# Idle matmuls at six more places, between the first and the second attention layer

**Profile.** The page is one execution under the profiler, slowest core; times in us unless marked ns, Lnnn a source line. Parts: engine busy times, 40 slices in busy tenths (PEclk is TensorE's granted clock), DMA queues, the critical chain, the costliest instruction groups (busy, mean ns, idle before and its releaser), DMA issues.

```text
span 229.1 us, 6123 instructions; the slowest of 8 cores (226.4 to 229.1 us)
## 1 busy us (share of the span) xinstructions
PE 195.4 (85%) x2388; PEld 131.8 (58%) x2388; DVE 146.7 (64%) x394; ACT 137.0 (60%) x286; POOL 47.5 (21%) x97
## 2 busy tenths in 40 slices
PE   0659998899998999898799899998978889887755
PEld 0559743565655665575577666666746664334633
DVE  3888649989988784445769795782535549702220
ACT  5673573887876666754253666679874551486242
POOL 6564000454401012000041030240332100000120
PEclk9995599999999999999589999999999999999997
DMA  4899621000000000000000000000000000000000
GB/s 89 55 378 269 201 74 33 4 5 1 4 3 1 4 6 4 0 3 0 1 4 1 4 4 4 3 4 3 1 3 0 0 3 0 4 2 3 0 1 11
DMA packets 7326, 6.78 MB, mean 30 GB/s; under 512 B 1837, under 2 KB 6274, under 8 KB 7298
## 3 DMA queue, kind: packets, MB, share of 16 engines
q1 hardware_dynamic: 7298, 6.40, 11.2%
HBM read 5.67 MB, written 0.07 MB: 25 GB/s over the span
## 4 chain that ended last, share of the span: by engine, by line
PE 63%; DVE 13%; ACT 8%; DMA 7%; issue 5%; SPq 2%; POOL 1%; DVEq 0%; ACTq 0%
PE o_acc L1180 12%; PE smax L1131 8%; PE st L1160 8%; DVE nmax L928 7%; PE spare L1300 7%; DMA wada<-in_wada 5%; PE spare L1347 4%; PE st L1220 4%; PE spare L1311 3%; PE spare L1113 3%; PE smax L1198 2%; PE spare L1227 2%; ACT probs L713 2%; DMA qx<-max_rows 2%; PE smax L1136 2%
## 5 line engine op out<-in xcount | busy, mean ns | idle before, releaser
L928 DVE TENSOR_REDUCE nmax<-smax 128x1 f32<-128x512 f32 (+3 forms) x144 | 78.0, 595 | 13.1 <-PE smax L1136 7.1
L713 ACT ACTIVATE probs<-st 128x512 f32<-128x512 f32 x120 | 65.0, 593 | 16.4 <-PE st L1160 11.5
L1131 PE MATMUL smax<-kx,qx 64*128 64x512 bf16 (+3 forms) x144 | 39.3, 353 | 4.4 <-DVE nmax L928 3.8
L1180 PE MATMUL o_acc<-probs,vx 128*9 128x128 f32 x960 | 38.1, 274 | 0.4 <-POOL probs L689 0.4
L1160 PE MATMUL st<-qx,kx 64*128 64x128 bf16 x416 | 31.7, 219 | 1.1 <-ACT probs L713 0.7
L660 POOL TENSOR_TENSOR rstd<-ve,minus_half 128x1 f32<-128x1 f32 (+1 forms) x17 | 10.4, 611 | 94.8 <-DVE ve L896 78.3
L1180 PEld LDWEIGHTS o_acc<-probs,vx 128*9 128x9 f32 x960 | 19.6, 89 | 9.7 <-issue 2.4
L1160 PEld LDWEIGHTS st<-qx,kx 64*128 64x128 bf16 x416 | 20.6, 95 | 7.7 <-ACT probs L713 3.9
L1131 PEld LDWEIGHTS smax<-kx,qx 64*128 64x128 bf16 x144 | 11.8, 93 | 21.1 <-DVE nmax L928 10.2
L759 ACT ACTIVATE kx<-spare,edge 128x512 bf16<-128x512 f32 (+1 forms) x19 | 12.6, 664 | 13.3 <-PE spare L1300 12.8
L1220 PE MATMUL st<-lay_k,ident 128*128 128x256 bf16 x126 | 19.5, 276 | 0.5 <-ACT probs L713 0.5
(11 more groups left out here) (139 smaller groups left out, 285.8 us busy)
## 6 DMA issues: line engine op xcount, KB each, us to landing
wada<-in_wada SPq DMA_DIRECT2D x3, 384.0 KB, 11.6
row<-in_row_vecs SPq DMA_DIRECT2D x1, 896.0 KB, 10.5
wqkv<-in_wqkv SPq DMA_DIRECT2D x3, 192.0 KB, 8.8
qx<-parts SPq DMA_DIRECT2D x12, 48.0 KB
wup<-in_wup SPq DMA_DIRECT2D x2, 256.0 KB, 7.1
wdown<-in_wdown SPq DMA_DIRECT2D x2, 256.0 KB, 8.3
wup<-in_wup SPq DMA_DIRECT2D x1, 341.0 KB
qx<-max_rows SPq DMA_DIRECT2D x18, 4.0 KB
```

The source lines that it names most:

```text
L713: nc.scalar.activation(probs[:, v % PROB_SLOTS, :], st[v % ST_BANKS][:, :], ACT.Exp, scale=SCALE).then_inc(exp_done, 1)
L928: nc.vector.tensor_reduce(nmax[:, n % NMAX_SLOTS, c:c + 1], smax[i % MAX_BANKS][:, 0:max_keys(j)], AX.X, ALU.max, negate=True).then_inc(sm ...
L1131: last = mm(smax[i % MAX_BANKS][:, 0:n], qx[l % 2][rows_, h % PLACES, q_slice(j)], kx[l % 2][rows_, k_place(l, h), 0:n], start=True, stop= ...
L1180: last = mm(o_acc[VW * r:VW * r + HD + 1, 128 * g:128 * g + 128], vx[l % 2][:, H * kt + R * g + r, :], probs[:, v % PROB_SLOTS, 128 * r:12 ...
```

**Starting point.**

- time of the profiled execution: 230.86 us
- span of the slowest core: 229.1 us
- spans of cores 0 to 7: 229.1, 228.2, 229.1, 228.3, 226.6, 227.6, 228.5, 226.4 us
- PE busy: 195.4 us (85%)
- DVE busy: 146.7 us (64%)
- ACT busy: 137.0 us (60%)
- PE's share of the chain that ended last: 63%

**Computes.**

```python
# block 0 (rotary attention, SwiGLU), block 1 (causal attention, GELU), shortened
attn = softmax(einsum('bnhd,bmhd->bhnm', q, k) * scale)
o = einsum('bhnm,bmhd->bnhd', attn, v).reshape(B, N, C)
x = x + g_msa * (o @ proj_w.T + proj_b)
h2 = modulate(rmsnorm(x, norm2_w), sh_mlp, sc_mlp)
x = x + g_mlp * (silu(h2 @ w1.T) * (h2 @ w3.T) @ w2.T)
...
xm = layernorm(x, g1, be1) * (1.0 + sc_a) + sh_a
scores = where(causal, einsum('bhqd,bhkd->bhqk', q, k) * scale, -inf)
x = x + gt_a * (softmax(scores) @ v @ Wproj + bproj)
```

**Modification.** Six entries are added to the table: 3 idle matmuls behind the last `rep` of q of chain 2, 4 behind each of two maxima of job 4, 4 behind the fold of job 3, 4 behind the projection of chain 4 in layer 0, and 4 behind the transposition of chain 3 for layer 1. In the order of the plan they follow on each other within numbers 193 to 206. Nothing else is touched.

```diff
 HEAT = {
+    ('rep', 2, 1, 'q', 3): 3, ('max', 4, 3): 4, ('fold', 3): 4, ('out', 4, 0): 4, ('max', 4, 6): 4, ('hT', 3, 1, 0): 4,
    
     ('oT', 5): 1, ('out', 5, 1): 1, ('hT', 5, 1, 1): 0, ('up', 5, 1, 0): 0, ('up', 5, 1, 1): 0, ('down', 5, 1): 4,
```

**Forecast.** It took most of the stretch as bound by PE, with cores 0 and 2 (229.1 us) setting the time. Core 2 gets 2.0 us back for 1.0 paid, core 0 gains 2.0: forecast 229.4 us, between 227.8 and 230.9 us.

**Effect.** Change in run time: -0.72%.

| | before | after |
|---|---|---|
| time, median of 7 runs each | 230.72 us | 229.02 us (228.39 to 229.87) |
| ratio, 95% interval | | 0.9928 (0.9905 to 0.9950) |
| time of the profiled execution | 230.86 us | 228.39 us |
| span of the slowest core | 229.1 us | 226.7 us |
| spans of all cores | 226.4 to 229.1 us | 225.4 to 226.7 us |

The times of before are the three runs shown ahead and four more. Medians are over all runs; the ratio of the variant with eleven idle matmuls, further down, leaves out one run of 237.85 us in which the cores of one die ran at about 0.9 of the clock.

What follows compares the result with a forecast made beforehand.

Steps and rivals of the forecast that it cites:

- The value of the low clock: Fold of job 3 to chain 4's transposition: 0.29 us back per us of low clock; 3.0, 2.0, 1.0 us on cores 0, 2, 7.
- The price: The 23 added matmuls at about 0.11 us each, 2.5 us in all; twelve fall into waits, eleven cost about 1.0 us.
- the eleven matmuls ahead of work on the path: Those behind the layout, first maximum and chain 3's transposition: about 1.0 us once small waits are taken off.
- the twelve others: Four behind the fold fall into a 0.51 us wait, eight behind projection and second maximum into a 1.18 us wait.
- The sum: For core 2, 2.0 us back for 1.0 us paid, so 1.0 us less; core 0 gains 2.0 us.
- core 2 would be the slowest afterwards: Core 2, at 229.1 us before like core 0, was called the likely slowest after the change, gaining 1.0 us.
- Part of it may be lost again: Later stages, where they wait for VectorE, may lose part of the gain again; no size given.
- The feared other side: The clock falls all the same, only later, and the eleven matmuls are paid for nothing: 231.5 us; slower had chance 0.18.

**Why the prediction was right, and where its terms were off.**

**The cause: PE's clock no longer falls.** Before, every core dropped to 0.50 of PE's clock, 1.2 GHz, somewhere between 107 and 112 us and stayed there for 3.4 to 10.3 us, in work that PE mostly bounds; after, all eight cores of the traced execution show 1.00, 2.4 GHz, there. From the fold of job 3 to that of job 4 (the transpositions of two attention outputs, on either side of the low stretch) the cores took 20.35 to 22.31 us before and 19.22 us after. With the same 23 matmuls only 16 columns wide, nothing else changed, the clock fell again on all cores, for 3.4, 6.8 or 10.2 us, the stretch took 20.37 to 22.33 us, and the kernel 231.13 us, ratio 1.0012 (0.9989 to 1.0035). The Trainium skill's page "TensorE: Matmul & The Clock Gate" (Part 1, "What's actually happening") says that PE's activity monitor grants either half or the full clock. The rows here agree: 0.50 and 1.00 in whole windows of the profile, and values between only where a change falls into one.

**The value of the low clock: mechanism right, size a little low.** The prediction compared core 0 with core 7 of before, 1.95 us for 6.8 us more of low clock, and took 0.29 us back for each: 3.0, 2.0 and 1.0 us for cores 0, 2 and 7. Against 19.04 us, what the stretch takes at full clock with matmuls in the waits alone, the three had lost 3.25, 2.20 and 1.31 us, 0.32 to 0.38 us for each us of low clock.

**The price: the term that was mis-sized most.** The prediction paid about 1.0 us for the eleven matmuls ahead of work on the path. It measured 0.62 us. Ahead of the fold, where seven stand (0.76 us at 0.11 each), the cores took 0.44 us longer, and 0.09 us of that came back before chain 3's transposition. The four behind that transposition (0.44 us at 0.11 each) cost 0.27 us. The trace of before shows one wait of 0.22 us ahead of a maximum there, just before the fold; more than that is hidden. That the twelve others would be free was right: with them alone the kernel took 228.51 us, ratio 0.9891 (0.9855 to 0.9928), and neither the fold of job 3 nor chain 4's first transposition came later than at full clock without them.

**The sum.** For core 2 it was 2.0 back, 1.0 paid, 1.0 us less; measured in the stretches, (21.24 - 19.22) - 0.44 = 1.58 us less, and on core 0 (22.29 - 19.22) - 0.44 = 2.63, where the prediction had 2.0. Both terms erred to the cautious side, and so the forecast of 229.4 us stands above the 229.02 us measured. That core 2 would be the slowest afterwards missed: with the stretch alike on all cores, what sets the slowest is above all how late it comes out of start-up. In the traced execution that was core 5, whose first mark stood at 89.58 us where the mean was 88.72. This adds chance to the time, and the forecast had no term for it.

**"Part of it may be lost again" did not happen.** From the fold of job 4 to that of job 8 it took 80.92 to 81.18 us before and 80.92 to 81.23 after. A lead won in the stretch passes through the later stages whole.

**The feared other side.** That the clock would fall all the same and the eleven be paid for nothing, 231.5 us, did not occur with all 23. The nearest case was the eleven alone, without the twelve in the waits: the clock still fell on three of eight cores of one execution and the time was 230.55 us, ratio 0.9970 (0.9947 to 0.9992).

**What to carry to other kernels.**

Where a slice of the profile shows PE at half clock just behind a run of small matmuls and waits, put idle matmuls into the waits themselves, behind the instruction whose successor waits: here twelve of them cost nothing and held the clock there on all cores of the traced execution. Give them work to stream: the same 23 instructions at 16 columns held nothing. Put none ahead of work on the path unless the waits alone don't hold it: there each costs up to its full 0.11 us. Judge the cure on all cores, as the slowest one sets the time, and price it at the full clock between marks that every core passes; over the stretch of the change these agreed within 0.03 us between cores, where the total differed by up to 1.5 us from run to run. Look at the end too: with the twelve alone the clock fell again behind the last transposition on four cores, for 0.5 to 0.9 us.

**What was not expected of the hardware.**

Eight cores that run the same instructions lose their clock at different times: before, core 0 near 107.7 us and core 7 near 111.4, and core 0 stayed low three times as long (10.2 us and 3.4). On core 7 the fall came 2 us after the last wait, while PE was busy again. It does not go by when a core gets there: with only the eleven ahead of work on the path, cores 0, 1 and 2 fell (fold of job 3 at 105.30, 105.03 and 105.87 us), and core 3 at 106.13 and core 7 at 104.78 us did not. The Trainium skill's page "TensorE: Matmul & The Clock Gate" (Part 1, "What's actually happening") says that the monitor's window runs freely and is not reset when a kernel starts; that would give such a spread, and the rows agree with it without proving it. Whether a wait costs the clock differed between cores here for no reason that the rows show, and one core that holds it shows nothing of the other seven.
